# Selective scan: ten of sixteen inputs on TensorE, eleven products on GpSimd, five on VectorE

### Which function is being tuned?

```python
A = -jnp.exp(A_log)
def step(h, inp):
    dt_t, B_t, C_t, x_t = inp
    h = jnp.exp(dt_t[:, :, None] * A) * h + (dt_t * x_t)[:, :, None] * B_t[:, None, :]
    y_t = jnp.einsum('ben,bn->be', h, C_t)
    return (h, y_t)
_, ys = jax.lax.scan(step, h0, xs)
y = ys.transpose(1, 0, 2) + xr * D
```

### What was edited?

States 0, 3, 6, 9, 12 and 14 get their input from GpSimd, the ten others from TensorE, two in a row (1,2 4,5 7,8 10,11), then 13 and 15. VectorE makes the products of states 0, 3, 6, 9 and 12, GpSimd the other eleven. GpSimd's input ring has two buffers, not three. Two waits, once written for strictly alternating inputs, now name the unit whose scan frees the buffer. `TURN_X` = 12, `TURN_B` = 6 and `build_step` stay as they are; `build_step` now runs over ten diagonals per chunk.

```diff
-BY_TENSOR = tuple(range(1, NST, 2))
-BY_GPSIMD = tuple(range(0, NST, 2))
-VECTOR_STATES = (2, 3, 6, 10, 12, 14)
+BY_GPSIMD = (0, 3, 6, 9, 12, 14)
+BY_TENSOR = tuple(n for n in range(NST) if n not in BY_GPSIMD)
+VECTOR_STATES = BY_GPSIMD[:5]
 POOL_STATES = tuple(n for n in range(NST) if n not in VECTOR_STATES)
...
-        NS, NI, ND, NH = 2, 3, 2, 7
+        NS, NI, ND, NH = 2, 2, 2, 7
...
-        tensor_turn = {u: i for i, u in enumerate(u for u in range(UNITS) if by_tensor(u))}
-        gpsimd_turn = {u: i for i, u in enumerate(u for u in range(UNITS) if not by_tensor(u))}
+        tensor_units = [u for u in range(UNITS) if by_tensor(u)]
+        gpsimd_units = [u for u in range(UNITS) if not by_tensor(u)]
+        tensor_turn = {u: i for i, u in enumerate(tensor_units)}
+        gpsimd_turn = {u: i for i, u in enumerate(gpsimd_units)}
...
                 turn = gpsimd_turn[u]
                 if turn >= NI:
-                    pool.wait_ge(s["scan"], u - 2 * NI + 1)
+                    pool.wait_ge(s["scan"], gpsimd_units[turn - NI] + 1)
...
                 if by_tensor(u):
-                    wait(act, "scan", u - 2 * ND + 1)
+                    if tensor_turn[u] >= ND:
+                        wait(act, "scan", tensor_units[tensor_turn[u] - ND] + 1)
                     out = decay[:, tensor_turn[u] % ND, :]
```

### Where does the old version spend its time?

How to read it: one execution, slowest core, us unless ns; L and a number is a source line. 1 busy time by engine, 2 the same in 40 slices (tenths; PEclk the granted TensorE clock), 3 DMA queues, 4 the chain that set the end, 5 groups by cost and what they waited for, 6 DMA issues and landing times. The chain is left out here.

```text
span 2322.4 us, 30864 instructions; the slowest of 8 cores (2310.0 to 2322.4 us)
## 1 busy us (share of the span) xinstructions
PE 1847.0 (80%) x11638; PEld 1015.5 (44%) x11638; DVE 1770.4 (76%) x1350; ACT 1149.0 (49%) x1995; POOL 1306.5 (56%) x636
## 2 busy tenths in 40 slices
PE   7896346878887878878887757388398999989998
PEld 3332134444444544444444432144133333368786
DVE  2899337999999999999999965678536776245666
ACT  3575344665657475756657520200113666644554
POOL 0243138999999999999999960122200111234663
PEclk9898659999999999999999989699687999999999
DMA  2377993443617171533527129566300000000000
GB/s 60 88 239 236 269 173 86 112 146 76 200 37 221 55 204 54 153 123 82 176 50 214 28 67 316 127 110 92 39 0 1 2 2 2 1 1 4 8 7 11
DMA packets 115778, 224.82 MB, mean 97 GB/s; under 512 B 44952, under 2 KB 51664, under 8 KB 115248
## 3 DMA queue, kind: packets, MB, share of 16 engines
q1 hardware_dynamic: 115632, 222.85, 36.4%
HBM read 151.81 MB, written 71.00 MB: 96 GB/s over the span
## 5 line engine op out<-in xcount | busy, mean ns | idle before, releaser
L714 POOL TENSOR_TENSOR b_hid<-b_hid,b_c_row 128x1024 f32<-128x1024 f32 x240 | 565.1, 2360 | 65.7 <-ACT b_carry L767 44.1
L860 PE MATMUL b_p_op<-b_diag_b,b_dtx_t 128*128 128x128 f32 x3072 | 400.1, 284 | 166.0 <-DVE b_hid L821 157.8
L860 PEld LDWEIGHTS b_p_op<-b_diag_b,b_dtx_t 128*128 128x128 f32 x3072 | 365.2, 195 | 330.3 <-DVE b_hid L821 184.0
L704 POOL TENSOR_TENSOR b_inp<-ahead_room,b_b_row 128x1024 f32<-128x1024 f32 x192 | 453.3, 2361 | 9.5 <-DMA b_b_row<-row_scratch 9.5
L899 PE MATMUL b_p_y<-b_hid,kept_ident 64*64 64x512 f32 x3072 | 374.1, 597 | 8.4 <-POOL b_hid L714 7.5
L821 DVE TENSOR_TENSOR_SCAN b_hid<-b_decay,b_carry,b_p_op 128x1024 f32<-128x1024 f32 x144 | 336.0, 2333 | 4.6 <-PE b_p_op L860 3.1
L821 DVE TENSOR_TENSOR_SCAN b_hid<-b_p_op,b_carry,b_inp 128x1024 f32<-128x1024 f32 x144 | 336.4, 2336 | 0.0
L767 ACT ACTIVATE b_carry<-b_hid 128x1 f32<-128x1 f32 x384 | 76.2, 199 | 340.0 <-DVE b_hid L821 336.2
L763 ACT ACTIVATE b_decay<-ahead_room,ahead_a_neg 128x1024 f32<-128x1024 f32 x192 | 217.6, 1134 | 0.0
L1597 DVE TENSOR_REDUCE g_part_max<-g_p_x 128x1 f32<-128x1024 f32 x128 | 153.9, 1216 | 82.5 <-PE g_p_x L1683 82.5
L763 ACT ACTIVATE b_p_op<-ahead_room,ahead_a_neg 128x1024 f32<-128x1024 f32 x192 | 211.7, 1103 | 0.2 <-issue 0.2
(11 more groups left out here) (210 smaller groups left out, 2622.9 us busy)
## 6 DMA issues: line engine op xcount, KB each, us to landing
b_c_row<-row_scratch SPq DMA_DIRECT2D x80, 512.0 KB, 15.1
b_b_row<-row_scratch SPq DMA_DIRECT2D x64, 512.0 KB, 15.0
xs_scratch<-a_xs SPq DMA_DIRECT2D x16, 768.0 KB, 6.6
dt_scratch<-a_dt SPq DMA_DIRECT2D x16, 768.0 KB, 7.3
dtx_scratch<-a_dtx SPq DMA_DIRECT2D x16, 768.0 KB, 6.2
ahead_room<-dt_scratch SPq DMA_DIRECT2D x24, 512.0 KB, 3.6
ahead_room<-dtx_scratch SPq DMA_DIRECT2D x24, 512.0 KB, 4.1
ahead_room<-xs_scratch SPq DMA_DIRECT2D x24, 512.0 KB
```

The source lines that it names most:

```text
L704: pool.tensor_tensor(inp[:, turn % NI, :], dtx[:, g % 2, :], b_row[:, i, :], ALU.mult).then_inc(s["input_pool"], 1)
L714: pool.tensor_tensor(h, h, c_row[:, i, :], ALU.mult).then_inc(s["product_pool"], 1)
L860: mm = pe.matmul(p_op[:, u % NS, block_of(b)], dtx_t[:, g % 2, block_of(b)], diag_b[:, k, block_of(b)], start=True, stop=True)
```

### What were the times without the change?

| | before |
|---|---|
| time, median of 3 runs | 2328.41 us |
| lowest and highest run | 2324.5, 2408.81 us |
| the profiled execution's own time | 2324.39 us |
| its span on the slowest core | 2322.4 us |
| VectorE busy | 1770.4 us (76%) |
| TensorE (PE) busy | 1847.0 us (80%) |
| GpSimd (POOL) busy | 1306.5 us (56%) |
| ScalarE (ACT) busy | 1149.0 us (49%) |
| VectorE scans, L821 | 384, 2.27 to 2.34 us each |
| VectorE products, L827 | 144, 1195 ns each |
| GpSimd products, L714 | 240, 2360 ns each |
| GpSimd inputs, L704 | 192, 2361 ns each |
| span 700 to 1400 us: VectorE, GpSimd, TensorE busy | 672.46, 653.47, 547.07 us |

### What was predicted before the run?

VectorE was taken to bound the kernel in the steady scan. From 2328 us, less 27 for products, plus 58 for waits ahead of scan 13 and 10 for the first group, came 2369 us, range 2338 to 2392.

### Faster or slower?

Run time went up by 1.7%.

The changed kernel is slower: the ratio of its time to that of the kernel before is 1.0168, with a 95% interval of 1.0114 to 1.0222; whether it is slower by more or by less than 2% stays open. In microseconds, 2367.74 and 2372.86 us stand against 2324.5 to 2328.92 us, so about 40 to 45 us are lost.

A forecast was written before the change was run, and what follows sets the result against it.

The forecast's parts named there:

- one product fewer on VectorE: Steady scan, VectorE: one product fewer saves 1.11 us per group, 27 us over 24 groups, if nothing else makes VectorE wait.
- TensorE's two extra inputs per group: Steady scan, TensorE: two inputs more per group at 2.05 us each, said to fit by load.
- VectorE waits about 2.5 us per group ahead of scan 13: TensorE holds for ScalarE's copy with the input of 13 behind it; VectorE waits 23 x 2.5 = 58 us.
- the forecast chain: From the end of scan 11: carry to 0.3, copy to 1.35, spread and sum to 2.7, input to 4.8 us.
- the first group costs 10 us more: First group: late diagonals for inputs 10, 11, 13 and 15 cost 16 us, less 6 for fewer B rows: +10 us.
- The rival by which the kernel gets faster: ScalarE's copy hides the wait behind the transposes; only the saving stays, minus the first group: about 2310 us; no separate chance.

### Why was the prediction right?

The outcome, stated outright: the change is slower because TensorE runs its list in order, and in the new list the transposes of the next group, with the wait for ScalarE's copy, come ahead of the input of state 13. VectorE stands idle for 2.4 us or more in each of 22 groups, 61.0 us in all on core 2, against a saving of 27 us. With only that order put back, and all ten inputs on TensorE and GpSimd's shorter ring kept, the time fell from about 2370 to 2325 us; with only that order imposed on the old kernel, it rose from about 2326 to 2408.2 and 2414.11 us.

- The forecast was 2369 us in a range of 2338 to 2392, and 2367.74 and 2372.86 us were measured. The mechanism was the one forecast; that the sum came within 4 us owes something to errors that met, as told below.
- That one product fewer on VectorE saves 1.11 us per group, 27 us in all, held. The step is 1.11 us in the new trace too, and there are 24 products fewer.
- That TensorE's two extra inputs per group fit by load held. With the order put back, all ten inputs are there, and TensorE is busy for 535.91 of the 600 us from 700 to 1300 us, with VectorE waiting for 15 us in all from 466 us to the end of the scan.
- That VectorE waits about 2.5 us per group ahead of scan 13, 58 us in all: it was 2.4 us in seventeen groups and 3.8 to 4.0 us in five, 61.0 us. At full clock the wait was right to 0.1 us, though each end of the forecast chain was a little off: counted from the end of scan 11, the input was put from 2.7 to 4.8 us and ran from 2.4 to 4.5 us. The chain left out the clock: in five groups the granted clock was 0.53 to 0.57 while the input of state 13 was made, and the input took 3.42 to 3.66 us, not 2.05. These five add about 8 us. So 58 and 61.0 us lie close partly because two errors met: the forecast counted 23 waits at full clock, while 22 stand here, five of them longer; the first group's wait, bound by its diagonals, is counted with the next point.
- That the first group costs 10 us more, 16 for late diagonals (the matrices of B that ScalarE builds for TensorE's inputs) less 6 for rows of B: this term was mis-sized on both sides. The waits ahead of scans 10, 11, 13 and 15 came to 2.5 + 6.4 + 7.5 + 7.3 = 23.7 us on core 2; the inputs of 11, 13 and 15 ran at a granted clock of 0.50 to 0.54 there and took 3.59 to 3.78 us, not 2.05, which is some 5 us of it. The old kernel's waits ahead of scans 6 and 7 of that group, 11.7 + 5.8 = 17.5 us, nearly vanished. The waits of the first group rose by 5.4 us on core 2, from 20.1 to 25.5, and by 2.1 and 3.4 us on cores 3 and 1. With the diagonals built earlier as well as the order put back, the kernel took 2308.5 to 2313.85 us, against 2320.28 to 2328.25 with the order alone.
- Not foreseen: where TensorE transposes B for the next chunk, the wait ahead of scan 7 is 1.2 us, not 0.4, in six groups, about 5 us in all; in the second group it fell instead, from 7.0 to 1.3 us on core 2 and from 12.9 to 1.3 us on core 1, where the old kernel waits for a load of x.
- The rival by which the kernel gets faster, a copy early enough to hide, did not come: ScalarE begins the copy 0.11 us after it begins to keep the carry of scan 11, in its place in the list, 0.96 us after the transposes are done.

Of the 44.9 us that the scan on core 2 grew (from 1053.9 to 1098.8 us, first scan to last), -26.6 + 61.0 + 5.4 account for 39.8, and the small waits for the rest. On cores 1 and 3 the scan grew by 40.5 and 39.9 us. The stages after the scan took 7.6 us less on core 2, but more on cores 1 and 3 of the same execution; why stays open.

### What carries over to other kernels?

When work is dealt out anew by position in a list, look for everything that is hung on the old positions. Here the transposes hung on "the spread of state 12", and that moved one step forward when the product before it went from state 10 to state 9; the copy on the other engine did not move with it. Load per engine said that the change fits, and it did; what must be followed is which item stands behind a cross-engine wait in an in-order list. And a wait of a few microseconds on TensorE is priced by what follows it at the clock then granted, not by the wait alone.

### What did the runs show of the hardware?

After the short hold for the copy, TensorE's clock fell in some groups and not in others. Busy time by stretch of core 2 of the changed kernel (PE, PEld, DVE, ACT, POOL busy us, then the granted clock, DMA share, GB/s), the input of state 13 in two neighbouring groups:

```profile
1040.50:1043.00 2.50, 2.50 (x24) 2.07 (x24) 0.15 (x2) 2.28 (x3) 2.30 (x1) 1.00 0.00 0
1086.30:1090.00 3.70, 3.70 (x24) 3.48 (x24) 0.00 (x0) 2.15 (x3) 3.70 (x2) 0.54 0.19 20
```

The first is the 2.4 GHz level; the second lies almost wholly at the 1.2 GHz level, and the same sixteen matmuls took 3.62 us, not 2.05. Before either, TensorE had stood idle for 2.01 us, with 1.2 us of spread and sum between. In all five groups with the longer wait the granted clock over the input was 0.53 to 0.57, and in the seventeen others it was 1.00 and the input took 2.05 us. What decides between the two is not shown. The page "TensorE: Matmul & The Clock Gate" of the Trainium skill, section "HAM oscillation — how this bites in real kernels", describes such a loss in every turn of a loop, after waits for a DMA that are longer than this hold. The trace shows the same kind of loss after 1.89 to 2.01 us without work, but in 5 of 22 groups only. In the old kernel with the order imposed, where TensorE stands idle for 1.11 us behind the transposes, sixteen of 23 waits were 4.0 us or more, and its mean clock was 0.919 to 0.924, against 0.930 to 0.935 in the kernel before. With the input put back ahead of the transposes the granted clock was 1.00 from 700 to 1300 us, as in the kernel before.

A second thing: the name of a releaser is only as good as the distance between two ends. In the changed kernel sixteen waits of 2.35 us were put down to a decay that ended 0.11 us after the input that VectorE really needed. With the input moved ahead of the transposes they all went.
